# Expert rows added into the output by accumulating scatters instead of a slot buffer and a combining stage

## The edit

The slot buffer and the last stage are gone. SyncE copies the input to the output in DRAM, two transfers of 128 KB in each of eight scan steps. GpSimd adds the Mamba output of each quad into the output with two accumulating transfers of 128 KB: for quads 0 to 5 at the ends of the scan steps 4 to 9, for quads 6 and 7 after the scan. It waits until these have landed, and then issues each block's result scatter as an accumulating scatter of 128 rows of 512 bytes into the output; the row number is now the token. The two rows of a token belong to different experts, so two scatters of different experts must not be in flight at once: scatter j waits until scatter j - 2 has landed, and where its expert differs from that of the block before, until scatter j - 1 has landed as well. That count is loaded from a table (`put_wait`), which VectorE fills after routing. The second copies of slot numbers are gone.

```diff
-        slot_rows = nc.dram_tensor("slot_rows", [N * TOP_K, D], F32, kind="Internal").ap()
...
+        put_base = sb("put_base", [1, LIST])
...
+        put_wait = sb("put_wait", [1, BLOCKS], I32)
...
-        ys = [carve([Q, TOP_K, D]) for _ in range(QUADS)]
-        res = [carve([Q, D]) for _ in range(QUADS)]
...
-        slots_v = slot_rows.rearrange("(b i k p s) d -> i p b k (s d)", b=BATCH, k=KC, p=P, s=TOP_K)
+        token_rows = out.rearrange("b t d -> (b t) d")
+        runs = "b (i q n) d -> i b q (n d)"
+        u_runs, out_runs = u.rearrange(runs, i=QUADS, q=16)
...
                for h in range(HEADS):
                     sp.dma_start(ebc[w][DS * h:DS * h + DS],
                                  src[h].partition_broadcast(DS)).then_inc(e_in[w], 16)
+                for b in range(BATCH):
+                    sp.dma_start(out_runs[i][b], u_runs[i][b]).then_inc(x_out, 16)
...
-            results_out(sp)
-            for i in range(QUADS):
-                for b in range(BATCH):
-                    sp.dma_start(ys[i][:, KC * b:KC * b + KC].rearrange("p k s d -> p k (s d)"),
-                                 slots_v[i][:, b]).then_inc(y_in[i], 16)
...
+            gp.iota(put_base[:, :], [[16, LIST // R8], [0, R8]], base=0, channel_multiplier=0,
+                    allow_small_or_imprecise_dtypes=True).then_inc(c_done, 1)
+
+            for b in range(BATCH):
+                gp.iota(rows[:, :, :].bitcast(U32)[:, :, D + 1].rearrange("p (i b k) -> p b i k", b=BATCH, k=KC)[:, b],
+                        [[KC * P, QUADS], [P, KC]], base=SEQ * b, channel_multiplier=1).then_inc(c_done, 1)
...
+            def add_mamba(r):
+
+                gp.wait_ge(x_out, 16 * BATCH * (r + 1))
+                gp.wait_ge(s_out, r + 1)
+                for b in range(BATCH):
+                    gp.dma_start(out_v[r][:, b], mamba_out[:, Q * r + KC * b:Q * r + KC * b + KC, :],
+                                 accum_op=ALU.add).then_inc(b_out, 16)
...
+                if i >= 4:
+                    add_mamba(i - 4)
             assert not all_rows
-
-
-            bound = gp.to_reg(N * TOP_K - 1)
-
-            def put(g, w):
-                gp.wait_ge(m_yo, R8 * g + w + 1)
+            for r in range(QUADS - 2, QUADS):
+                add_mamba(r)
+            gp.wait_ge(b_out, 16 * BATCH * QUADS)
+            gp.wait_ge(r_put, 1)
+
+
+            bound = gp.to_reg(N - 1)
+
+            def put(j):
+
+                g, w = j // R8, j % R8
+                landed = 16 * ((j - 1) // R8 + 1) if j <= R8 else gp.value_load(
+                    put_wait[0:1, j:j + 1], min_val=16, max_val=16 * LIST // R8)
+                if j >= 2:
+                    gp.wait_ge(m_out[(j - 2) % R8], 16 * ((j - 2) // R8 + 1))
+                if j >= 1:
+                    gp.wait_ge(m_out[(j - 1) % R8], landed)
+                gp.wait_ge(m_yo, j + 1)
                 gp.wait_ge(m_in[w], 16 * (g + 1))
                 gp.indirect_dma_start(
-                    out=slot_rows, out_offset=bass.IndirectOffsetOnAxis(ap=xin[w][:, D + 1:D + 2].bitcast(U32), axis=0),
-                    in_=yo[w], in_offset=None, bounds_check=bound, oob_is_err=False).then_inc(m_out[w], 16)
+                    out=token_rows, out_offset=bass.IndirectOffsetOnAxis(ap=xin[w][:, D + 1:D + 2].bitcast(U32), axis=0),
+                    in_=yo[w], in_offset=None, bounds_check=bound, oob_is_err=False,
+                    compute_op=ALU.add).then_inc(m_out[w], 16)
 
             for j in range(BLOCKS):
-                put(j // R8, j % R8)
+                put(j)
+            results_out(gp)
...
-            for i in range(QUADS):
-                act.wait_ge(f_res, i + 1)
-                for b in range(BATCH):
-                    act.dma_start(out_v[i][:, b], res[i][:, KC * b:KC * b + KC, :]).then_inc(o_out, 16)
-            act.wait_ge(o_out, 16 * BATCH * QUADS)
...
+                link(ve_.tensor_tensor(be[0:1, 0:BLOCKS - 1, 0], bn[0:1, 1:], bn[0:1, 0:BLOCKS - 1], ALU.not_equal))
+                ve_.scalar_tensor_tensor(out=put_wait[:, 1:], in0=be[0:1, 0:BLOCKS - 1, 0], scalar=16.0,
+                                         in1=put_base[:, 0:BLOCKS - 1], op0=ALU.mult, op1=ALU.add).then_inc(r_put, 1)
...
-            ve_.wait_ge(s_out, QUADS)
-            for i in range(QUADS):
-                a = ve_.tensor_tensor(quad(acc, i), quad(acc, i), quad(mamba_out, i), ALU.add)
-            a.then_inc(f_acc, 1)
-            ve_.wait_ge(f_acc, 1)
-            ve_.wait_ge(m_yo, BLOCKS)
-            results_out(ve_)
-
-            for i in range(QUADS):
-                ve_.wait_ge(y_in[i], 16 * BATCH)
-                ve_.tensor_tensor(res[i], ys[i][:, :, 0, :], ys[i][:, :, 1, :], ALU.add).then_inc(f_sum, 1)
-                ve_.wait_ge(f_sum, i + 1)
-                ve_.tensor_tensor(res[i], res[i], quad(acc, i), ALU.add).then_inc(f_res, 1)
```

More of the change, by code:

```diff
@@ L110, in build @@
         ones = sb("ones", [P, P])
-        slot1 = sb("slot1", [P, TILES], U32)
         gate1 = sb("gate1", [P, TILES])
@@ L278, in build @@
         g_aU, s_aU = sem("aU_ready_gpsimd"), sem("aU_ready_scalar")
-        g_meta = sem("second_meta_written")
+        g_meta = sem("second_gate_written")
         e_in = sems("ecum_in", 2)
@@ L286, in build @@
         m_out = sems("expert_rows_out", R8)
[L287 to L290, removed]
+        x_out = sem("input_copied_out")
+        b_out = sem("mamba_added_out")
+        r_put = sem("put_waits_ready")
         block = ctx.enter_context(nc.Block())
@@ L298, in build @@
         u_v, out_v = tiles_view(u), tiles_view(out)
-        slots_v = slot_rows.rearrange("(b i k p s) d -> i p b k (s d)", b=BATCH, k=KC, p=P, s=TOP_K)
+        token_rows = out.rearrange("b t d -> (b t) d")
+        runs = "b (i q n) d -> i b q (n d)"
+        u_runs, out_runs = u.rearrange(runs, i=QUADS, q=16), out.rearrange(runs, i=QUADS, q=16)
         ecum_v = ecum_rows.rearrange("(i m h) t -> i h m t", m=Q, h=HEADS)
@@ L435, in _ @@
                     allow_small_or_imprecise_dtypes=True).then_inc(c_done, 1)
-            for s in range(TOP_K):
-                ids = rows[:, :, :].bitcast(U32)[:, :, D + 1] if s == 0 else slot1[:, :]
-                for b in range(BATCH):
-                    gp.iota(ids.rearrange("p (i b k) -> p b i k", b=BATCH, k=KC)[:, b],
-                            [[TOP_K * KC * P, QUADS], [TOP_K * P, KC]], base=TOP_K * SEQ * b + s,
-                            channel_multiplier=TOP_K).then_inc(c_done, 1)
+            gp.iota(put_base[:, :], [[16, LIST // R8], [0, R8]], base=0, channel_multiplier=0,
[3 more added lines that the diff above has]
+                        [[KC * P, QUADS], [P, KC]], base=SEQ * b, channel_multiplier=1).then_inc(c_done, 1)
             def ln(g, w):
@@ L455, in ln @@
                 gp.tensor_tensor(nbias[w], nmean[w], rstd[w], ALU.mult).then_inc(a_nb, 1)
-            gp.wait_ge(c_done, 11 + TOP_K * BATCH)
+            gp.wait_ge(c_done, 12 + BATCH)
             rolled(gp, QUADS, XD, 0, XD, ln)
@@ L488, in scatter @@
                         gp.tensor_copy(rows[:, :, D], gate1[:, :]).then_inc(g_meta, 1)
-                        gp.tensor_copy(rows[:, :, :].bitcast(U32)[:, :, D + 1], slot1[:, :]).then_inc(g_meta, 1)
-                        gp.wait_ge(g_meta, 2)
+                        gp.wait_ge(g_meta, 1)
                     gp.indirect_dma_start(
@@ L603, in make_aU @@
                 act.wait_ge(r_a, 1)
-                act.wait_ge(c_done, 11 + TOP_K * BATCH)
+                act.wait_ge(c_done, 12 + BATCH)
                 for m in range(Q):
@@ L781, in _ @@
             h0.then_inc(v_halo, 1)
-            ve_.wait_ge(c_done, 11 + TOP_K * BATCH)
+            ve_.wait_ge(c_done, 12 + BATCH)
             ve_.wait_ge(a_lg, QUADS)
@@ L1022, in _ @@
             rolled(ve_, BLOCKS + 1, 4, 1, R8, moe, done=4)
-            ve_.wait_ge(s_out, QUADS)
-            for i in range(QUADS):
-                a = ve_.tensor_tensor(quad(acc, i), quad(acc, i), quad(mamba_out, i), ALU.add)
-            a.then_inc(f_acc, 1)
-            ve_.wait_ge(f_acc, 1)
-            ve_.wait_ge(m_yo, BLOCKS)
-            results_out(ve_)
-            for i in range(QUADS):
-                ve_.wait_ge(y_in[i], 16 * BATCH)
-                ve_.tensor_tensor(res[i], ys[i][:, :, 0, :], ys[i][:, :, 1, :], ALU.add).then_inc(f_sum, 1)
-                ve_.wait_ge(f_sum, i + 1)
-                ve_.tensor_tensor(res[i], res[i], quad(acc, i), ALU.add).then_inc(f_res, 1)
         @block.tensor
         def _(pe):
-            pe.wait_ge(c_done, 11 + TOP_K * BATCH)
+            pe.wait_ge(c_done, 12 + BATCH)
             for i in range(QUADS + PE_LAG):
```

## The computation

```python
def reference(u, ...):                       # u: 2 x 2048 x 128, float32
    xn = _layernorm(u)
    return u + _mamba2(xn) + _moe(xn)

# _mamba2: in-projection, causal conv of 4 taps, SiLU, state-space scan
#   (2 heads x 128, state 64), gate with silu(z), RMS norm, out-projection to 128

def _moe(x, gate_w, w1, w2, w3):             # 8 experts, top 2, hidden 341
    xt = x.reshape(-1, 128)                  # 4096 tokens
    logits = jnp.einsum('nc,ec->ne', xt, gate_w)
    top_vals, top_idx = jax.lax.top_k(logits, 2)
    top_w = jax.nn.softmax(top_vals, axis=-1)
    route = zeros(N, 8).at[arange(N)[:, None], top_idx].set(top_w)
    h1 = jnp.einsum('nc,ehc->enh', xt, w1)
    h2 = jnp.einsum('nc,ehc->enh', xt, w2)
    expert_out = jnp.einsum('enh,ech->enc', silu(h1) * h2, w3)
    return jnp.einsum('ne,enc->nc', route, expert_out).reshape(x.shape)
```

## The kernel as it stood

| | |
|---|---|
| median of 3 runs | 393.09 us (391.03 to 394.76) |
| the profiled execution, its own time | 390.05 us |
| its span | 388.1 us |
| busy: PE, DVE, POOL, ACT | 319.9, 253.8, 208.3, 174.1 us |
| granted TensorE clock, mean | 0.936 |
| result scatters (L524), first and last start | 211.9 and 363.5 us |
| mean rate of all transfers | 92 GB/s |

### Its profile

How to read it: one execution, slowest core, us unless ns; L and a number is a source line. 1 busy time by engine, 2 the same in 40 slices (tenths; PEclk the granted TensorE clock), 3 DMA queues, 4 the chain that set the end, 5 groups by cost and what they waited for, 6 DMA issues and landing times.

```text
span 388.1 us, 7814 instructions
## 1 busy us (share of the span) xinstructions
PE 319.9 (82%) x2304; PEld 268.7 (69%) x2305; DVE 253.8 (65%) x514; ACT 174.1 (45%) x429; POOL 208.3 (54%) x227
## 2 busy tenths in 40 slices
PE   1799885975998859999599999999999999999300
PEld 0694332645674737667489999999999999999200
DVE  6726998893799998999774454544444354444565
ACT  4823586560637355372314544444444444444100
POOL 7710770787778888877853444344444435444300
PEclk9999898997899999899779999999999999999855
DMA  6799200231303032230220222121212112121199
GB/s 167 217 402 348 65 27 20 69 97 34 88 22 90 23 95 63 58 91 21 68 56 15 65 66 57 55 66 55 65 50 68 48 57 62 55 62 37 44 325 288
DMA packets 41043, 35.54 MB, mean 92 GB/s; under 512 B 6083, under 2 KB 36655, under 8 KB 41021
## 3 DMA queue, kind: packets, MB, share of 16 engines
q1 hardware_dynamic: 32349, 24.71, 22.4%
q0 software_dynamic: 4320, 8.47, 6.2%
q10 hardware_dynamic: 4352, 2.10, 1.8%
HBM read 17.78 MB, written 15.84 MB: 87 GB/s over the span
## 4 chain that ended last, share of the span: by engine, by line
POOL 46%; issue 33%; PE 7%; DMA 4%; ACT 3%; DVE 3%; SPq 2%; POOLq 0%; DVEq 0%
POOL sorted_rows L491 18%; POOL slot_rows L524 18%; PE bank L1059 3%; POOL work L478 3%; POOL work L506 3%; POOL work L514 3%; PE bank L1117 2%; DMA work<-slot_rows 2%; SPq L406 2%; PE bank L1051 2%; POOL work L467 1%; ACT work L606 1%; ACT rows L540 1%; DMA slot_rows<-work 1%; ACT decay L622 1%
## 5 line engine op out<-in xcount | busy, mean ns | idle before, releaser
L1240 PE MATMUL bank<-work 128*128 128x128 f32 x852 | 115.2, 276 | 3.2 <-DVE work L989 2.7
L524 POOL DMA_INDIRECT slot_rows<-work x71 | 70.9, 999 | 82.3 <-ACT work L687 79.5
L1240 PEld LDWEIGHTS bank<-work 128*128 128x128 f32 x852 | 106.2, 192 | 5.0 <-issue 4.0
L1000 DVE TENSOR_TENSOR work<-bank,work 128x384 f32<-128x384 f32 x71 | 39.5, 557 | 68.6 <-PE bank L1240 67.0
L491 POOL DMA_INDIRECT sorted_rows<-rows,dest x64 | 74.3, 1161 | 17.9 <-issue 17.6
L775 DVE SCALAR_TENSOR_TENSOR work<-work,w_conv 128x512 f32<-128x512 f32 x72 | 64.8, 941 | 0.5
L1273 PE MATMUL bank<-w_exp,work 128*128 x426 | 59.3, 275 | 0.7 <-ACT work L687 0.7
L1273 PEld LDWEIGHTS bank<-w_exp,work 128*128 128x128 f32 x426 | 53.3, 192 | 0.8 <-issue 0.8
L687 ACT ACTIVATE work<-bank,work 128x128 f32<-128x128 f32 x71 | 26.1, 368 | 56.5 <-PE bank L1273 56.5
L679 ACT ACTIVATE work<-bank 128x384 f32<-128x384 f32 x71 | 34.9, 491 | 29.1 <-PE bank L1240 29.1
L989 DVE COPY work<-w_exp 128x682 f32 x71 | 36.3, 513 | 16.9 <-PE bank L1240 13.4
(11 more groups left out here) (151 smaller groups left out, 455.2 us busy)
## 6 DMA issues: line engine op xcount, KB each, us to landing
sorted_rows<-work SPq DMA_DIRECT2D x9, 520.0 KB, 6.7
work<-sorted_rows SPq DMA_DIRECT2D x71, 65.0 KB, 1.8
work<-slot_rows SPq DMA_DIRECT2D x16, 256.0 KB, 6.1
acc<-in_u SPq DMA_DIRECT2D x16, 128.0 KB, 2.7
work<-ecum_rows SPq DMA_DIRECT2D x16, 128.0 KB, 3.2
work<-work SPq DMA_DIRECT2D x16, 128.0 KB, 2.5
out<-work ACTq DMA_DIRECT2D x16, 128.0 KB, 5.3
w_exp<-in_w1T SPq DMA_DIRECT2D x1, 1364.0 KB
```

Of the source, the lines that this page charges most:

```text
L524: gp.indirect_dma_start(out=slot_rows, out_offset=bass.IndirectOffsetOnAxis(ap=xin[w][:, D + 1:D + 2].bitcast(U32), axis=0), in_=yo[w], in ...
L1000: ve_.tensor_tensor(am[o], bank[5 + o][:, 0:HP], s1[o], ALU.mult).then_inc(m_a, 1)
L1240: t = pe.matmul(to[:, P * k:P * k + P], weights[:, P * k:P * k + P], x, start=True, stop=True)
```

## Timing with the edit

Change in run time: +5.2%.

| | before | after |
|---|---|---|
| median | 392.06 us (390.96 to 394.76) | 411.2 us (408.59 to 413.42) |
| ratio, 95% interval | | 1.0521 [1.0471, 1.0572] |
| the profiled execution, own time / span | 390.05 / 388.1 us | 413.42 / 411.7 us |
| busy: PE, POOL | 319.9, 208.3 us | 333.1, 274.0 us |
| first and last start of the result scatters | 211.9, 363.5 us | 235.5, 404.4 us |

The change made the kernel 5.2% slower. The profiled execution of after was the slowest of its runs, and that of before was faster than its median, so the span is 23.6 us longer where the medians differ by 19.

What follows compares the result with a forecast made beforehand. It took accumulating scatters, at 2.65 us per block, to bound the expert stage in place of TensorE's 2.12 us cadence. Sum: 393 - 22 + 11 + 4 + 38 + 10 = 434 us, forecast as 430, range 398 to 465.

Steps and rivals of the forecast that it cites:

- The last stage removed: End of the kernel: everything behind the last scatter's landing, at 366.12 us of a 388.1 us span, goes, saving 22 us.
- The Mamba adds in the scan: Scan stage on GpSimd: eight accumulating transfers ahead of the last sorted-row scatter, 1.4 us each, delay the expert stage about 11 us.
- The late first scatter: Start of the expert stage: the last four adds and their landing hold the first result scatter back about 6 us, partly hidden.
- The scatter's round trip: Expert stage: two accumulating scatters in flight give 2.65 us per block, 0.53 us more, 38 us over 71 blocks.
- Changes of expert: Expert stage: seven changes of expert, each waiting for both scatters, add about 1.5 us each, 10 us.
- The way to the other side: Adding costs next to nothing, scan transfers fit GpSimd's waits, cadence stays 2.12 us: about 383 us; faster by over 1% given 0.09.

## Looking back

### Why the prediction was right in direction and range, and which of its terms were wrong

The main cause. The changed kernel is slower by 5.2% (411.2 against 392.06 us) because its result scatters start late and at first go one at a time, and not because adding in DRAM is slow. They start late because the Mamba output is added by sixteen transfers that GpSimd must issue. They go singly because the code makes each of the scatters 1 to 8 wait for the one before, whatever its expert. Both starve TensorE, whose block buffers come free only when scatters land. With only that wait taken from scatters 1 to 7 the kernel took 395.96 us; with only the Mamba adds left out, 386.27; with both, 377.91, which is 3.7% below the kernel before (but lacks the Mamba term). Freeing the scatters is worth 15.2 us beside the adds, and 8.4 without them. In the traces it shortens the expert stage by 17.1 us beside the adds and by 13.5 without; the rest goes with a scan that ended later in the kernel with both taken out than in the one without the adds alone (first block turned at 206.4 against 198.8), though its code is the same.

- **The last stage removed: 22 us forecast, 14 measured.** I took off all that lay behind the landing of the last scatter. From the last block's turn on TensorE to the end, the span was 30.5 us before and 16.7 after. In the changed kernel the last scatters queue on GpSimd: the last block is turned at 395.0 and its scatter starts at 404.35, 9.4 us later, where it was 5.9 before. It takes some 3.4 us to land, 0.8 more than a plain one, and 3.9 us more pass to the end of the span; what fills these was not found.

- **The Mamba adds in the scan: 11 us forecast, near.** The forecast took the eight of the sixteen transfers that stand ahead of the last scatter into the sorted list. A pair of them takes 2.60 us of GpSimd, 1.3 each against the 1.4 assumed. The second-last of GpSimd's small power operations starts at 212.2 to 213.1 us in three profiled kernels with the adds (the changed one, one with the first scatters freed, one with plain scatters), and at 196.1 to 202.0 in three without (the kernel before, and two that leave the adds out): 13 us by the means. Four pairs are 10.4 us; where the rest comes from was not tested. VectorE's product with the decay matrix (128x512) also took longer in the three kernels with the adds, 1.56 us on average against 1.15 in the two that leave them out and 0.99 before. My reading that GpSimd's only real waits in the scan stage were the 11 us ahead of its power operations left out 6.5 us ahead of another operation.

- **The late first scatter: 6 us forecast, 4 of it in the sum; too small.** I counted the last four adds; behind the scan's last work on GpSimd stand six. The first result scatter came 23.6 us later than before, 12.6 of which is the scan. The other 11 us are these six adds (7.4 us) and their wait. With the first scatters freed to go two at a time, and so only this delay left, the expert stage was 163.2 us in place of 155.5: 8 us.

- **The scatter's round trip: 2.65 us per block forecast, 38 us in all; wrong, it costs TensorE nothing.** I laid GpSimd's 0.97 us, a queue, 2.67 us of transfer and a restart end to end, which made 4.2 us, put 1.1 us on top for the adding, and halved the 5.3 for two in flight. But the profile counts a scatter's transfer from the start of its own GpSimd instruction, so I had GpSimd's time in twice. The chain of the changed kernel shows it:

```profile
320.10 3.26 DMA out<-work
```

  GpSimd's scatter there runs from 320.10 for 1.82 us. In the kernel before it was no other: the 2.67 us begin at 363.45, where the last scatter starts. (The rows themselves move later: GpSimd's part of the first accumulating scatter runs from 235.52 to 237.18, up to 237.0 its queue has no packet, and all 144 come between 237.2 and 239.1.) From issue to landing the median is 3.4 us for the accumulating scatter and 2.6 for the plain one, GpSimd's time included:

```profile
DMA to landing us min/median/max: 2.7/3.4/4.9
```

  Where each scatter waits for the one before, most accumulating ones start 4.05 us apart, not 5.3, and plain ones 3.0, not 4.2. Half of 4.05 is 2.03, under TensorE's 2.12; so two in flight suffice, and from the tenth scatter on one can start each 1.85 us (GpSimd's 1.55 and a gap of 0.30). The 1.1 us put on top for the adding was near the 0.8 measured (3.4 - 2.6), of which 0.58 is GpSimd's own longer time.

- **Changes of expert: 10 us forecast; wrong, they cost TensorE's stage nothing.** Each costs GpSimd some 2.2 us, and GpSimd wins back 0.27 us (2.12 - 1.85) in every block after it. Experts have 8 to 10 blocks here, so it has caught up, or nearly, by the next change. With both causes above taken out and these waits kept, the stage was 155.6 us.

- **The first scatters, one at a time: not in the forecast at all.** The code shows it: for j up to 8 the count waited for is a constant that stands for scatter j - 1. I took the rule from its description, by which only a change of expert makes a scatter wait for the one just before. In the trace the first nine start 3.7 to 5.6 us apart, 4.2 on average. Freeing scatters 1 to 7 (scatter 8 stands at a change of expert) brought 411.2 us to 395.96.

So the sum of 434 us, rounded down to a forecast of 430, held two large terms that are zero (48 us), against terms that were missing or too small (15 for the single scatters, 4 for the late start, 2 in the scan) and a gain at the end that was 8 us too large. Put right, it gives 415 us, against 411.2 measured; the profiled executions, from which most of these numbers come, lie 23.6 us apart and the medians 19.

That the direction and the range came out right is luck. Without the 48 us the same sum gives 386 us, faster than the 393 it set out from; the first scatters going singly, which it did not have, brought the loss instead. The way to the other side that the forecast named, with adding that costs next to nothing, adds that fit into the scan's waits and a cadence kept at 2.12 us, was half true: the cadence was kept, and the adds did not fit.

### What to carry to other kernels

A latency is a cost only where it sets a rate: compare the round trip divided by the transfers in flight with the cadence of the engine that leads, and see from which moment the profile counts a transfer: here the time to landing holds the issuing instruction's own time. Then look at the edges of the loop apart from its middle: here the steady state was free, and the first scatters, with a wait written more strictly than the rule demands, cost 15 us. Before a transfer is moved to an engine, see what that engine's next operations release: eight transfers of 1.3 us on GpSimd, ahead of the last scatter into the sorted list, came with an expert stage that began 13 us later, and six more, ahead of the first result scatter, lengthened it by 8.

### What the runs showed of the hardware

An accumulating scatter of 128 rows of 512 bytes holds GpSimd for 1.55 us where the plain one holds it for 0.97, and lands in 3.4 us against 2.6. From 285 to 360 us, in mid-stage, GpSimd's DMA queue in the changed kernel had this many packets and this share of the 16 engines (queue, kind: packets, MB, share), for 34 scatters:

```profile
q0 software_dynamic: 4895, 2.09, 33.5%
```

With plain scatters, all else the same, the same stretch has, for 34 too:

```profile
q0 software_dynamic: 1088, 2.06, 8.1%
```

That is 4.5 times the packets and four times the engines' time for the same bytes. One accumulating scatter has 144 packets, 16 of them under 512 bytes, so 128 for its 128 rows; one plain scatter of the kernel before has 16 beside the small ones for as many rows. It did not show in the time: with 71 accumulating scatters and no stall the expert stage took 155.6 us, against 155.5 before. The Trainium skill ("Collectives: The Full Stack", "The bandwidth ceiling: the fold count and why AG ≠ RS ≠ AR") says of the reduce step of a collective that its add needs two source reads, and so twice the read descriptors of a copy. That page does not speak of scatters, and a doubling would not give the 4.5 measured here; the profile counts 15.68 MB read from DRAM both with adding and with plain scatters, so no run here shows the second read.

After its long stalls TensorE ran slower for a while: behind 6.06 us of idle time six matmuls took 1.49 us, and 0.83 us a few groups later. The granted clock of the stretch from 235 to 276 us was 0.86, a mean of TensorE's two levels (1.2 and 2.4 GHz); behind it, without waits for blocks, it was 0.99, nearly all at the upper level.

```profile
241.25 1.49 PE L1237 MATMUL bank<-work 128*128 128x128 f32 x6
...
244.78 0.83 PE L1237 MATMUL bank<-work 128*128 128x128 f32 x6
```

So a wait of TensorE cost more than its own length here. Of the 24.8 us by which the expert stage grew, 18.8 were waits for blocks. The other 6.0 are the same matmuls taking longer: some 1345 of them were busy for 158.5 us from 214 to 395 us (19.00, 23.09 and 116.41 us in three stretches), where they were busy for 152.46 us in the stage of the kernel before, and 152.29 in the kernel with both causes taken out, both at a granted clock of 1.00.
